# Lane numbers sent to all partitions for two chunks at a time into four buffers, in place of four chunks into two

**Profiler page.** The page is one execution under the profiler, slowest core; times in us unless marked ns, Lnnn a source line. Parts: engine busy times, 40 slices in busy tenths (PEclk is TensorE's granted clock), DMA queues, the critical chain, the costliest instruction groups (busy, mean ns, idle before and its releaser), DMA issues. The chain is left out here.

```text
span 8006.0 us, 210968 instructions
## 1 busy us (share of the span) xinstructions
PE 4701.3 (59%) x72152; PEld 4150.4 (52%) x72390; DVE 5603.0 (70%) x12705; ACT 2418.0 (30%) x8641; POOL 1899.3 (24%) x1929
## 2 busy tenths in 40 slices
PE   2500111016565666788666666688856666678879
PEld 2400101005555555788565665688845566568854
DVE  4999999995555555899744444599954444479980
ACT  0023333333333333100244444300044444410026
POOL 0000000004444444000245455300045555520000
PEclk9955555556666556666667777666667776766669
DMA  4800000007687676455344444454434444445436
GB/s 141 322 4 0 0 0 0 0 11 149 149 150 147 145 148 152 131 130 130 107 134 137 136 135 137 128 130 129 127 110 136 137 138 136 137 125 130 130 95 241
DMA packets 818455, 945.47 MB, mean 118 GB/s; under 512 B 79216, under 2 KB 675803, under 8 KB 818285
## 3 DMA queue, kind: packets, MB, share of 16 engines
q1 hardware_dynamic: 726492, 693.15, 34.7%
q0 software_dynamic: 91520, 250.84, 8.4%
q10 hardware_dynamic: 404, 1.05, 0.0%
HBM read 556.87 MB, written 387.94 MB: 118 GB/s over the span
## 5 line engine op out<-in xcount | busy, mean ns | idle before, releaser
L1301 PE MATMUL psum<-ring 128*128 128x64 bf16 x45504 | 2499.8, 227 | 1503.2 <-issue 1142.8
L1301 PEld LDWEIGHTS psum<-ring 128*128 128x128 bf16 x45504 | 2238.5, 121 | 1764.6 <-issue 1600.3
L592 ACT ACTIVATE ring<-psum,ring 128x64 f32<-128x64 f32 x7584 | 1664.3, 340 | 2243.4 <-remote 837.0
L681 POOL DMA_INDIRECT posts<-ring x1896 | 1852.8, 977 | 2027.7 <-ACT ring L592 1578.4
L1071 DVE COPY ring<-store 128x384 bf16 x1896 | 530.6, 280 | 1379.9 <-remote 748.9
L1075 DVE TENSOR_SCALAR ring<-ring,lane_f 128x512 bf16<-128x512 bf16 x3792 | 1195.6, 357 | 6.7 <-DMA ring<-lanes_d 5.1
L1325 PE MATMUL psum<-ring 128*128 128x64 bf16 x15168 | 1027.2, 241 | 161.4 <-DVE ring L1118 161.0
L1325 PEld LDWEIGHTS psum<-ring 128*128 128x128 bf16 x15168 | 969.1, 170 | 220.5 <-DVE ring L1118 219.9
L1318 PE MATMUL psum<-ring 128*128 128x64 bf16 x7584 | 600.7, 247 | 126.3 <-DVE ring L1114 121.8
L1221 PE MATMUL psum<-ident,store 128*128 128x128 f32 x448 | 81.7, 366 | 1006.2 <-DVE store L880 698.9
L600 ACT ACTIVATE ring<-ring 128x16 bf16<-128x16 bf16 x474 | 102.8, 217 | 1841.3 <-DMA ring<-posts 1841.3
(11 more groups left out here) (222 smaller groups left out, 3344.7 us busy)
## 6 DMA issues: line engine op xcount, KB each, us to landing
ring<-posts SPq DMA_DIRECT2D x474, 516.0 KB, 3.8
ring<-lanes_d SPq DMA_DIRECT2D x474, 512.0 KB
out<-ring SPq DMA_DIRECT2D x200, 250.0 KB, 2.0
ring<-delta_d SPq DMA_DIRECT2D x632, 74.5 KB
posts<-store SPq DMA_DIRECT2D x2, 20640.0 KB, 116.2
posts<-store SPq DMA_DIRECT2D x2, 20124.0 KB, 89.0
posts<-ring POOLq DMA_INDIRECT x1896
user_rows<-total SPq DMA_DIRECT2D x1, 1568.0 KB, 5.9
```

What stands on the lines that cost most here:

```text
L592: last = nc.scalar.activation(of, psum[:, n, b * F:(b + 1) * F], ACT.Copy, scale=vring[:, h, c * BLOCK + b:c * BLOCK + b + 1])
L681: pool.indirect_dma_start(out=posts[:, :], out_offset=bass.IndirectOffsetOnAxis(ap=dring[:, h, c:c + 1], axis=0), in_=msg[:, n, :], in_off ...
L1301: last = pe.matmul(psum[:, n, b * F:(b + 1) * F], hot[c][:, k, b * P:(b + 1) * P], xt[c][:, (k * PARTS + x) * F:(k * PARTS + x + 1) * F], ...
```

**Old kernel.**

- median of 3 runs: 8013.12 us
- the profiled execution, its own time: 8007.84 us
- its span in the profile: 8006.0 us
- TensorE, VectorE, ScalarE, GpSimd busy: 59%, 70%, 30%, 24%
- transfers of lane numbers: 474 of 512.0 KB
- transfers of `delta_d` rows (first layer only): 632 of 74.5 KB

**Computes.**

```python
def _propagate(all_emb, rows, cols, vals):
    acc = all_emb
    x = all_emb
    for _ in range(N_LAYERS):              # 3
        x = jax.ops.segment_sum(vals[:, None] * x[cols], rows, num_segments=N_NODES)
        acc = acc + x
    return acc / (N_LAYERS + 1)
...
users_emb = all_users[users] + _upsample_nearest(mm_users[users])
items_emb = all_items + _upsample_nearest(mm_items)
rating = users_emb @ items_emb.T
rating = rating + bias_user[users] + bias_item.T
return jax.nn.sigmoid(rating)
```

**Change tried.** The two buffers of four chunks become four buffers of two chunks in the same memory, each with its own semaphore. SyncE issues two transfers of half the size for each group of four chunks, each as soon as VectorE is done with the two chunks that its buffer held; VectorE waits for a buffer ahead of every second chunk.

```diff
-        idx = [ring[:, h * 1024:(h + 1) * 1024].bitcast(BF16) for h in range(2)]
+        idx = [ring[:, h * 512:(h + 1) * 512].bitcast(BF16) for h in range(4)]
...
-        s_idx = [sem(f"s_idx{h}") for h in range(2)]
+        s_idx = [sem(f"s_idx{h}") for h in range(4)]
...
                     for h in range(2):
-                        sp.wait_ge(s_hots, i * 8 + (done + h * 4 + 4))
-                        sp.sem_inc(s_sppace, 1)
-                        sp.dma_start(idx[h], lanes_d[0:1, bass.ds(i * (8 * CHUNK) + (CH0 + h * 4) * CHUNK, 4 * CHUNK)].broadcast_to([P, 4 * CHUNK])).then_inc(s_idx[h], 16)
+                        for q in (h * 2, h * 2 + 1):
+                            sp.wait_ge(s_hots, i * 8 + (done + q * 2 + 2))
+                            sp.sem_inc(s_sppace, 1)
+                            sp.dma_start(idx[q], lanes_d[0:1, bass.ds(i * (8 * CHUNK) + (CH0 + q * 2) * CHUNK, 2 * CHUNK)].broadcast_to([P, 2 * CHUNK])).then_inc(s_idx[q], 16)
                         if layer == 0:
...
-                            if c == 0:
-                                dve.wait_ge(s_idx[h], i * 16 + (layer * BODIES + 1) * 16)
+                            if c % 2 == 0:
+                                dve.wait_ge(s_idx[n // 2], i * 16 + (layer * BODIES + 1) * 16)
                             for k in range(2):
-                                last = nc.vector.tensor_scalar(hot[c][:, k, :], idx[h][:, c * CHUNK:(c + 1) * CHUNK],
+                                last = nc.vector.tensor_scalar(hot[c][:, k, :], idx[n // 2][:, c % 2 * CHUNK:(c % 2 + 1) * CHUNK],
                                                                lane_f[:, k:k + 1], None, ALU.is_equal)
```

**Effect.** Run time stayed within half a per cent, up by 0.25%.

The changed kernel takes 8035.8 us (median of 15 runs, 8021.6 to 8042.69) against 8014.98 us of the kernel before (15 runs on the same chip): 1.0025 of its time, 95% interval 1.0017 to 1.0033. It is slower by 20.8 us, a fifth of the 110 us that were forecast. The profiled execution took 8032.07 us, its span is 8030.2 us.

A forecast was written before the change was run, and what follows sets the result against it. The prediction took the first layer's DMA queue as full, so one more transfer adds 0.7 us to each of 158 halves: 110 us over the kernel before, with no change in the other layers, gives 8123 us, range 8025 to 8240 us.

The forecast's parts named there:

- the 110 us that were forecast: First layer: 0.7 us more for each of 158 halves, since part of the added transfer may fill slack.
- no wait for lane numbers was there to win back: Whole run: VectorE lost only 5.1 us to lane numbers, and buffer sets are refilled no later than before.
- the whole price: First layer alone: 80 to 205 us over 158 halves, taken as 110 us; chance of slower 0.77.
- the first layer's queue as full: First layer: row copies land some 9 us after issue, about a 9.1 us half, so added work lengthens the half.
- the new transfer's time: First layer: one more transfer per half costs 0.5 to 1.3 us, taken as 0.7 us.
- no change in the second and third layers: Second and third layers: nothing waits for lane numbers there, so their time stays the same.
- 0.8 us of gaps: First layer's queue: packets fill only 54.3% of the time, so each of five transfers per half costs some 0.8 us idle.
- 0.5 us of engine time per half: First layer: 256 packets of 135 ns against 128 of 212 ns, 7.4 us of engine time over 16 engines.
- The 212 ns: Second layer, almost only lane numbers: time of one engine for a 4 KB packet, used to estimate 135 ns for 2 KB.
- The way to the other side: Smaller, earlier pieces let row copies and scatters between; a seventh of 340.0 us waiting goes, about 7965 us; faster 0.08.

**Why the prediction was wrong in size, and right in direction.**

**What held.** The forecast said slower, because no wait for lane numbers was there to win back and the change adds a transfer and 128 packets to every half of a loop body (four chunks). VectorE lost 5.1 us to lane numbers before and 3.3 us after, and the kernel became slower: 1.0025 of its time, 20.8 us. That the direction came out right was in part luck: the whole price was put into the first layer, and two thirds of the measured growth (12.7 of 19.3 us in the first halves of the three layers) lie in the two layers for which no change was forecast.

**The main cause.** It is the number of transfers that end on all 16 DMA engines, 948 in place of 474. One extra transfer of a mere 64 B to each of 16 partitions, sent behind each old transfer, already made the kernel 1.0041 of its time (30.7 us, 65 ns per transfer). The same 64 B sent to one partition, which leaves one data packet and one completion on one engine, made no difference (0.9992, interval 0.9983 to 1.0001). Doubling the packets inside one transfer made none either (0.9998). Splitting each transfer in two at the same moment took 39.6 us, splitting it in four 104.7 us: 84 and 74 ns per extra transfer. The time that the packets take on the engines is not the price: the queue's share of it rose most with the change (34.7% to 37.7% of the span, for 20.8 us), less with the split in two (36.3%, for 39.6 us) and hardly with the 64 B to 16 partitions (35.2%, for 30.7 us), though these are on three chips.

**Who pays.** In the second and third layers TensorE does, in its own time: it hardly waits for another engine there. On one chip, in 1000 us of the second layer, a matmul took 77.3 ns with one transfer per half, 77.6 ns with two, 79.4 ns with four and 75.9 ns without lane numbers, partly in longer matmuls (52.6, 52.6, 53.6 and 51.6 ns) and partly in waits for which the profile shows no cause, "issue" (24.2, 24.5, 25.2 and 23.8 ns). Longer waits for issue are not what the change itself shows: they summed to 1142.8 us before and 1140.7 us after. Nor is a lower TensorE clock: when the change was measured again its runs had a median granted clock of 0.669, a mix of its two levels, against 0.666 of the kernel before, and were 1.0020 of its time. Loading of instructions is not it as far as the profile lists it, for those queues carried 39 packets in the whole run, before and after. Why TensorE feels a transfer's end on the DMA engines is not shown by any run here. Nor do the runs separate the 16 small data packets of that 64 B transfer to 16 partitions from its 16 completions, though 128 more data packets inside one transfer cost nothing. By the packet counts, the 474 transfers of 64 B added 2 packets each when sent to one partition and 32 each when sent to 16. The Trainium skill ("DMA: Bandwidth & Descriptors", section "Why a DMA increments its semaphore by 16 and not by 1") says that each engine that takes part posts its own increment, as a strongly ordered write that lands only after that engine's data. The counts here agree, with one packet of completion for each engine that had one of data. That the ordered write is what costs remains a conjecture.

**The step that failed.** The forecast read the first layer's queue as full, because a row copy (a `delta_d` row sent to all partitions) landed some 9 us after its issue and a half of a loop body takes 9.1 us, and so added the new transfer's time, 0.5 to 1.3 us, to each of 158 halves of that layer alone. The first half of the first layer grew only by 6.6 us of 1438.3, 0.04 us per half. With each transfer split in two at the same moment, and nothing else changed, it grew by 0.3 us, while the second and third layers grew by 16.3 and 14.2 us (against a kernel that took the time of the kernel before on that chip). So the new transfer's time was not added to the half; the queue's packets filled 54.3% of the engines' time before and 58.5% after, in the same 300 us, for almost as many halves. VectorE's wait for row copies did grow by 23.9 us, and TensorE's wait for VectorE in that layer by 25.4 us, but its idle time for issue shrank there by 17.9 us, which made most of it up. A long landing time beside a period of the same length does not prove that the period is made of it.

**The second step that failed.** The forecast expected no change in the second and third layers, because nothing waits there for lane numbers. They grew by 6.5 and 6.2 us, as much as the first layer: 0.044 us (20.8 us / 474) per half over all three. Traffic that nobody waits for still has a price: leaving out the lane-number transfers of these two layers made the kernel 51.9 us faster, 164 ns for each whole transfer.

**The gaps that were taken for a price.** The forecast put 0.8 us of gaps to each transfer, from the idle share of a queue it believed full, and 0.5 us of engine time per half to the doubled packets. The engine time came out near that: 4.2% of 300 us more over 32 halves of the first layer, 0.4 us each. It was not paid in the kernel's time, as the shares above show; the gaps have no counterpart in any run. The 212 ns that the forecast gave a packet of 4 KB are a mean over the 128 data packets and 16 completions of a transfer, so a data packet by itself took more, up to 238 ns (estimated from the same row, with a completion at nothing); this changes nothing in the outcome.

**Why the change costs only half of the split.** The way to the other side in the forecast, that earlier pieces help, is true for a part. The change issues the two transfers of a half at different moments, each when its two chunks are used. With both issued at the later moment, and all else as in the change, the kernel took 1.0048 of the time before (interval 1.0034 to 1.0062) against 1.0020 and 1.0025 of the change (intervals up to 1.0030 and 1.0033), in comparisons on different chips. So issuing them apart gives back about half of the 39 us. How it does is not shown.

**What to carry to other kernels.**

A wait that the profile does not show cannot be won back, and a split of a transfer that nobody waits for is not free: here each extra transfer that ended on all 16 DMA engines cost 65 to 84 ns when it was issued with another, and 36 to 44 ns in the change, in loops where hardly anything waited for it. Count transfers, not only bytes and packets, and test a suspected full queue by adding a transfer to it before charging a transfer's whole time to the loop. Where a transfer must be split, issue the pieces apart.

**What the runs showed of the hardware.**

- Doubling a transfer's packets from 128 of 4 KB to 256 of 2 KB, inside one transfer, changed the time by 0.6 us in 7841.7 (0.9998, interval 0.9982 to 1.0014), and the queue's share of the engines' time stayed at 34.7%.
- A transfer of 64 B to one partition beside every large one cost nothing in 474 times (0.9992), the same to 16 partitions 65 ns each.
- TensorE stood idle some 600 times per 1000 us of the second layer, about half a microsecond each, without waiting for any engine. On one chip the mean rose with the DMA transfers beside it, 0.472 to 0.541 us; from the kernel before to the change it did not (0.564 and 0.554 us).
- Cutting a transfer by partitions (64 and 64) cost 103.9 us, more than twice as much as cutting it by columns (39.6 us on another chip, 39.3 us for the change with both transfers at the later moment on the same one), and the scatters' packets took 133 ns in place of 117 ns beside it.
- The kernel before took 7841.7 to 8014.98 us on the chips used, a spread of 2.2%, more than eight times the effect that was measured: only comparisons on one chip could show it.
